# Key product of the channel mix in three half-precision products, expert weights split in place, and the routed blocks written out

**Trace summary.** The page is one execution under the profiler, slowest core; times in us unless marked ns, Lnnn a source line. Parts: engine busy times, 40 slices in busy tenths (PEclk is TensorE's granted clock), DMA queues, the critical chain, the costliest instruction groups (busy, mean ns, idle before and its releaser), DMA issues. The chain is left out here.

```text
span 643.7 us, 12939 instructions
## 1 busy us (share of the span) xinstructions
PE 590.7 (92%) x3909; PEld 457.2 (71%) x3910; DVE 421.7 (66%) x821; ACT 378.8 (59%) x646; POOL 180.2 (28%) x257
## 2 busy tenths in 40 slices
PE   6799889999999999999989887997999999999992
PEld 2477668888888888888978675854666665666661
DVE  3553697888889788878898797642545444545440
ACT  4796989978688877885984655321323333333320
POOL 3212343221633116310252012301232223322232
PEclk8999999999999999999999998998999999999996
DMA  6999622461254424384559969639877777777862
GB/s 216 400 413 391 262 80 63 132 178 37 85 156 156 152 83 146 132 299 148 188 197 308 347 221 310 216 83 169 121 121 118 111 120 113 119 119 119 121 104 38
DMA packets 126017, 110.93 MB, mean 172 GB/s; under 512 B 95504, under 2 KB 108688, under 8 KB 125584
## 3 DMA queue, kind: packets, MB, share of 16 engines
q1 hardware_dynamic: 118816, 100.85, 54.7%
q0 software_dynamic: 7152, 9.44, 9.0%
HBM read 45.19 MB, written 45.09 MB: 140 GB/s over the span
## 5 line engine op out<-in xcount | busy, mean ns | idle before, releaser
L1223 PE MATMUL psum<-xs,Ws 128*128 128x256 f16 x960 | 114.4, 275 | 8.6 <-DMA xs<-xrow 6.9
L1223 PEld LDWEIGHTS psum<-xs,Ws 128*128 128x128 f16 x960 | 94.4, 99 | 23.1 <-issue 4.8
L482 POOL DMA_INDIRECT out<-m_y,m_to x39 | 60.6, 1555 | 167.7 <-DMA out<-m_y,m_to 126.8
L1257 PE MATMUL psum<-W,m_x 128*128 x234 | 80.7, 345 | 7.8 <-issue 7.4
L1258 PE MATMUL psum<-W,m_x 128*128 x234 | 80.6, 345 | 0.0
L1259 PE MATMUL psum<-W,m_x 128*128 x234 | 80.4, 344 | 0.0
L1025 DVE TENSOR_TENSOR m_h<-m_sg,psum 128x512 f32<-128x512 f32 x39 | 26.8, 688 | 60.6 <-PE psum L1259 58.5
L1115 PE MATMUL psum<-c_mk_,aw_c 128*128 128x256 f32 x256 | 60.5, 382 | 1.6 <-DVE g_h L993 0.8
L671 ACT ACTIVATE m_sg<-psum 128x512 f32<-128x512 f32 x39 | 23.3, 597 | 62.6 <-PE psum L1259 62.6
L1257 PE MATMUL psum<-W,m_hT 128*128 x195 | 54.3, 279 | 5.9 <-DMA m_hT<-m_parts 5.9
L1122 PE MATMUL psum<-aw_c,c_st_ 128*128 128x256 f32 x256 | 58.0, 380 | 0.7 <-ACT c_st_ L581 0.7
(11 more groups left out here) (215 smaller groups left out, 1233.8 us busy)
## 6 DMA issues: line engine op xcount, KB each, us to landing
raw<-expert_w SPq DMA_DIRECT2D x40, 480.0 KB, 4.2
rows<-zeros SPq DMA_DIRECT2D x32, 544.0 KB, 11.2
pairs<-pair SPq DMA_DIRECT2D x32, 480.0 KB, 4.8
W<-pairs SPq DMA_DIRECT2D x7, 1920.0 KB, 11.0
xin<-x SPq DMA_DIRECT2D x8, 256.0 KB, 3.4
xres<-x SPq DMA_DIRECT2D x8, 256.0 KB, 3.4
ctxin<-ctx SPq DMA_DIRECT2D x8, 256.0 KB, 3.2
out<-x SPq DMA_DIRECT2D x8, 256.0 KB, 3.2
```

The costliest lines, as they stand in the source:

```text
L482: g.indirect_dma_start(out=out, out_offset=bass.IndirectOffsetOnAxis(ap=M["to"][at6][:], axis=0), in_=M["y"][at6 % 3][:], in_offset=None, ...
L1223: last = pe.matmul(ps[:, m * TOK:(m + 1) * TOK], Ws[:, s, part, at:at + P], x_part[c], start=(c == 0 and part == 0 and x_part is high), st ...
L1257: pe.matmul(ps, x_of(0, c), w_of(0, c), start=(c == 0), stop=False)
```

**Starting point.**

- median of three runs: 644.8 us
- the profiled execution, its span: 645.49 us, 643.7 us
- TensorE (PE) busy: 590.7 us, 92%
- VectorE (DVE) busy: 421.7 us, 66%
- ScalarE (ACT) busy: 378.8 us, 59%
- GpSimd (POOL) busy: 180.2 us, 28%
- moved by DMA: 110.93 MB
- pieces of weights stored, and loaded back: 32 x 480 KB, 7 x 1920 KB and the last expert

**Computes.**

```python
def _L0_attn_ref(x, ...):
    h = _layer_norm(x, ln1_g, ln1_b); hh = _time_shift(h)
    k = (h * tm_mk + hh * (1 - tm_mk)) @ Wk.T        # v and r in the same way
    wkv = _wkv_run(k, v, tm_first, tm_decay)
    x = x + jax.nn.sigmoid(r) * wkv @ Wo.T
    h = _layer_norm(x, ln2_g, ln2_b); hh = _time_shift(h)
    kk = (h * cm_mk + hh * (1 - cm_mk)) @ Wkey.T     # the key product, 256 -> 1024
    kv = jax.nn.silu(kk) @ Wval.T
    sr = jax.nn.sigmoid((h * cm_mr + hh * (1 - cm_mr)) @ Wcr.T)
    return x + sr * kv
...
x = x + _L0_attn_ref(_layernorm(x), ...)
x = x + _L0_xattn_ref(..., _layernorm(x), ctx)       # a scan over the tokens
x = x + _L0_ffn_ref(_layernorm(x), ...)              # top 2 of 8 experts, and 2 shared experts
```

**Change tried.** Five things are changed together.

- The key product runs as three half-precision products. The weight is split once (key_high, key_low), the mixed activation in every item (c_khigh, c_klow).
- The mixes keep one normalised, scaled tensor h and one difference d, and form `d * share + late h` for each mix on VectorE; before, ScalarE wrote two scaled copies for each mix and VectorE added them.
- The weight pieces are split straight into their final place. The first 28 of 40 go once their place is free, the last 12 during the first routed blocks, with the shared experts' weights' place as a landing buffer. The trip through memory is gone.
- TensorE's routed blocks are all written out; ScalarE and SyncE write out six more.
- The order lists, the banks (BANK) and the WARM products are new.

```diff
+AT_START = GROUPS_FROM + UNROLL
-WARM = dict(t_turn={0: 26, 1: 8, 3: 11}, t_k={0: 6, 1: 7}, t_v={3: 9}, t_o={0: 3, 1: 2}, e_g0={6: 14}, down={0: 8})
+WARM = dict(t_turn={0: 24}, t_k={0: 7, 2: 4}, t_o={0: 6, 1: 8}, c_turn={0: 14}, c_cr={0: 7, 1: 4}, d_yT={7: 7}, e_down0={7: 5}, down={0: 9, 1: 8, 2: 9})
...
-            def store_pair(j):
-                def step(p):
-                    if p >= E_S:
-                        sp.wait_ge(S["p_lo"][j], p + 1)
-                        at = (p - E_S) * EXPERT_COLS + j * SPLIT
-                        sp.dma_start(pairs_dram[:, :, at:at + SPLIT], pair[j % 2][:]).then_inc(S["pair_out"][j], 16)
...
+            def load_raw(n):
+                if n < EARLY_PIECES:
+                    after(sp, S["p_lo"], n - 1)
+                    sp.dma_start(raw_of(n), expert_w[n]).then_inc(S["raw_in"][n % 2], 16)
+                else:
+                    sp.wait_ge(S["p_lo"], n - PIECES + 1)
+                    sp.wait_ge(S["e_down"], ITEMS * E_STEPS)
+                    sp.dma_start(raw_of(n), expert_w[n]).then_inc(S["late_in"][n % PIECES], 16)
...
-            def parts(now, late, src, name, ready):
-                m = MIXES.index(name)
+            def turned_h(h, src, ln, ready):
                 for c in range(HC):
-                    piece = src[:, c * TOK:(c + 1) * TOK].rearrange("p (n t) -> p n t", n=NS)
-                    act_fn(now[:, c, :].rearrange("p (n t) -> p n t", n=NS), piece, ACT.Identity, bias=mixes[:, 2, m, c:c + 1], scale=mixes[:, 1, m, c:c + 1])
-                    last = act_fn(late[:, c, :, 1:T1], piece, ACT.Identity, bias=mixes[:, 4, m, c:c + 1], scale=mixes[:, 3, m, c:c + 1])
+                    last = act_fn(h[:, c, :, 1:T1], src[:, c * TOK:(c + 1) * TOK].rearrange("p (n t) -> p n t", n=NS), ACT.Identity,
+                                  bias=V[ln + "_b"][c], scale=V[ln + "_g"][c])
                 last.then_inc(ready, 1)
...
+            def c_khigh(i):
+                act.wait_ge(S["c_mixk"], i + 1)
+                after(act, S["c_kk"], i, 4)
+                act_fn(C["kparts"][:, 0], C["mixk"][:], ACT.Identity).then_inc(S["c_khigh"], 1)
...
+            def p_hi(n):
+                if n < EARLY_PIECES:
+                    act.wait_ge(S["raw_in"][n % 2], 16 * (n // 2) + 16)
+                else:
+                    act.wait_ge(S["late_in"][n % PIECES], 16 * ((n - EARLY_PIECES) // PIECES) + 16)
+                e = n // PIECES - E_S
+                if 0 <= e < over_t:
+                    act.wait_ge(S["t_x1"], ITEMS)
+                elif over_t <= e < over_c:
+                    act.wait_ge(S["c_x2"], ITEMS)
+                elif e >= over_c:
+                    act.wait_ge(S["d_xf"], ITEMS)
+                    act.wait_ge(S["d_x3"], ITEMS)
+                act_fn(split_of(n, 0), raw_of(n), ACT.Identity).then_inc(S["p_hi"], 1)
...
+            for b in range(AT_START):
                 silu(b, b % 2)
                 h_high(b, b % 2)
-            with act.Fori(0, GROUPS) as group:
+                for n in range(EARLY_PIECES + 2 * b, min(EARLY_PIECES + 2 * b + 2, ALL_PIECES)):
+                    p_hi(n)
+            with act.Fori(1, GROUPS) as group:
...
-            def mix(now, late, ready):
-                v.tensor_tensor(now[:].rearrange("p c (n t) -> p (c n) t", n=NS), now[:].rearrange("p c (n t) -> p (c n) t", n=NS),
-                                late[:, :, :, 0:T].rearrange("p c n t -> p (c n) t"), ALU.add).then_inc(ready, 1)
+            def step_of_h(d, h, ready):
+                v.tensor_tensor(d[:].rearrange("p c n t -> p (c n) t"), h[:, :, :, 1:T1].rearrange("p c n t -> p (c n) t"),
+                                h[:, :, :, 0:T].rearrange("p c n t -> p (c n) t"), ALU.subtract).then_inc(ready, 1)
+
+            def mix(dst, d, h, share, ready):
+                for c in range(HC):
+                    last = v.scalar_tensor_tensor(dst[:, c, :].rearrange("p (n t) -> p n t", n=NS), d[:, c], V[share][c], h[:, c, :, 0:T], ALU.mult, ALU.add)
+                last.then_inc(ready, 1)
+
+            def p_lo(n):
+                dve.wait_ge(S["p_hi"], n + 1)
+                v.tensor_tensor(split_of(n, 1), raw_of(n), split_of(n, 0), ALU.subtract).then_inc(S["p_lo"], 1)
...
             def c_kk(j):
                 def step(i):
-                    pe.wait_ge(S["weights_in"][1], 16)
-                    pe.wait_ge(S["c_mixk"], i + 1)
-                    project(take_bank(f"c_kk{j}", i, "c_s", i * 4 + j + 1), Wkey, C["mixk"], S["c_kk"], (2 * j, 2 * j + 1))
+                    ps = take_bank(f"c_kk{j}", i, "c_s", i * 4 + j + 1)
+                    pe.wait_ge(S["key_low"], HC)
+                    keep_clock(ps, f"c_kk{j}", i)
+                    pe.wait_ge(S["c_klow"], i + 1)
+                    for m, o in enumerate((2 * j, 2 * j + 1)):
+                        for c in range(HC):
+                            for part, x_part in ((0, 0), (0, 1), (1, 0)):
+                                last = pe.matmul(ps[:, m * TOK:(m + 1) * TOK], Wkey[:, part, c, o * P:(o + 1) * P], C["kparts"][:, x_part, c],
+                                                 start=(c == 0 and part == 0 and x_part == 0), stop=(c == HC - 1 and part == 1))
+                    last.then_inc(S["c_kk"], 1)
                 return step
...
+                pe.wait_ge(S["p_lo"], e * PIECES + (E_S + 1) * PIECES)
...
+            def entries_of(b):
+                return [b + 1] if b + 1 < BLOCKS else []
...
-            late = (LAST_EXPERT_FROM - GROUPS_FROM) // UNROLL
-            with pe.Fori(0, late) as group:
-                group_of_blocks(group)
-            pe.wait_ge(S["b_weights"][1], 16 * GROUPS_FROM)
-            with pe.Fori(late, GROUPS - 1) as group:
-                group_of_blocks(group)
-            for b, w in zip(range(BLOCKS - 2, BLOCKS), group_of_blocks(GROUPS - 1)):
-                down(b, b % 2, w)
+            w = dict(enumerate(w))
+            for b in range(GROUPS_FROM, BLOCKS):
+                w |= dict(zip(entries_of(b), gate_up(b, b % 2, w[b], entries_of(b))))
+                down(b - 2, b % 2, w.pop(b - 2))
+            for b in range(BLOCKS - 2, BLOCKS):
+                down(b, b % 2, w[b])
```

More of the change, by code:

```diff
@@ L52 @@
 GROUPS = BLOCKS // UNROLL
[L53 to L63 removed]
+EARLY = E_S + 5
@@ L73 @@
     e_g e_u e_silu e_h e_hi e_lo e_down e_base base_out
-    b_sum b_to b_gu b_silu b_h b_hhi b_hlo b_down b_y acc_out""".split()
-PER_PIECE = "raw_in p_hi p_lo pair_out".split()
+    p_hi p_lo b_sum b_to b_gu b_silu b_h b_hhi b_hlo b_down b_y acc_out""".split()
 def build(nc, x, ctx, vecs, attn_w, expert_w, router_w, out):
@@ L146, in build @@
             raw = [sb(staging, f"raw{j}", [P, SPLIT]) for j in range(2)]
-            pair = [sb(staging, f"pair{j}", [P, 2, SPLIT], F16) for j in range(2)]
+            D0 = dict(dl=sb(staging, "d_dlt", [P, 2, SEQS, T]), kT=sb(staging, "d_kTt", seqs1), w_row=sb(staging, "d_w_row", seqs1))
             staged = before_staging - nc.sbuf_bytes_remaining
@@ L217, in build, with raw_of, split_of @@
         E_STEPS = len(CHUNKS) // 2
-        MIXES = ["tm_mk", "tm_mv", "tm_mr", "cm_mk", "cm_mr"]
+        late_raw = [Ws[:].bitcast(F32).rearrange("p s a n -> p (s a n)")[:, j * SPLIT:(j + 1) * SPLIT] for j in range(PIECES)]
+        def raw_of(n):
+            return raw[n % 2][:] if n < EARLY_PIECES else late_raw[n % PIECES]
+        def split_of(n, part):
+            p, j = divmod(n, PIECES)
+            return Ws[:, p, part, j * SPLIT:(j + 1) * SPLIT] if p < E_S else W[:, p - E_S, part, j * SPLIT:(j + 1) * SPLIT]
         def after(eng, sem, i, per=1):
@@ L337, in first_x @@
                 sp.wait_ge(S["zeroed"], 16 * E_R * ROUTES)
-                for j in range(PIECES):
-                    sp.wait_ge(S["p_lo"][j], E_ALL)
-                    sp.wait_ge(S["pair_out"][j], 16 * E_R)
+                sp.wait_ge(S["p_lo"], EARLY_PIECES)
+                sp.wait_ge(S["d_xf"], ITEMS)
+                sp.wait_ge(S["d_x3"], ITEMS)
                 load_x(0, 0)
                 load_x(1, 1)
-            load_consts(); load_raw(1)(0); load_x_item(0); load_router(); load_attention(0); load_raw(3)(0); load_x_item(1)
@@ L366, in _ @@
-            load_raw(2)(9); store_pair(0)(9); store_base(6); store_pair(3)(9); store_pair(2)(9); first_x(); store_base(7)
-            for b in range(GROUPS_FROM):
+            load_x_item(0); load_consts(); load_ctx(0); load_attention(0); load_raw(0); load_router(); load_attention(1)
+            load_raw(1); load_attention(2); zero_rows(7)(0); zero_rows(1)(0); zero_rows(0)(0); zero_rows(3)(0)
+            zero_rows(2)(0); zero_rows(5)(0); zero_rows(4)(0); zero_rows(6)(0); load_x_item(1); load_residual_x(0)
@@ new lines, in _ @@
+            load_raw(13); turn_shared_x(5); load_raw(14); load_raw(15); load_raw(16); load_raw(17); load_ctx(7)
+            load_raw(18); load_raw(19); store_base(4); load_raw(20); load_raw(21); turn_shared_x(6); load_raw(22)
```

(120 more changed lines are left out.)

343 lines of the change are left out of this document (149 added, 194 removed).

**Estimate beforehand.** TensorE, busy 92% of the span, was taken to bound the kernel. 644.8 - 14.7 (key product) - 6 (written-out blocks) - 5 (round trip) + 3 (late pieces) = about 622 us; predicted 621 us, range 607 to 633 us.

**Outcome.** The edit cost 1.2% of the run time.

The changed kernel takes 653.75 us (median of four runs, 651.39 to 656.66) against 644.9 us for the kernel before: 1.0125 times as long, with a 95% interval of 1.0089 to 1.0160. The profiled execution, the shortest of the four (651.39 us), has a span of 649.6 us; that of the kernel before had 643.7 us.

The account below looks back on a forecast made before the run.

Parts of the forecast that it names:

- two smaller terms: Routed blocks written out, 6 us taken back; split weights' round trip through memory gone, 5 us taken back.
- The key product saves 14.7 us of TensorE: Key product on TensorE: 128 float32 products, 60.5 us, become three half-precision products each, 45.8 us: 14.7 us less.
- Written-out blocks give back 6 of the 7.4 us: Routed blocks: writing them out removes the loop's ends, 7.4 us of TensorE issue waits in 8 stops; 6 us back.
- Without the round trip of the weights through memory: Split weights: 31 MB of 110.9 MB goes; of TensorE's 6.9 us wait for the turned shared input, 5 us back.
- VectorE has room: ScalarE and VectorE: both have room for the added splits and mix work, since fewer weight pieces are split early.
- The late pieces cost 3 us: First routed blocks: the last 12 pieces, split two per block, may delay the chain to the down product: 3 us.
- The prediction's strongest case against itself: Six routed blocks: two pieces in series between gate and down product, 4.3 us each, 26 us; about 647 us.

**Why the prediction was wrong.**

The forecast was a gain of 23 us, and the kernel became 8.85 us slower. **The main cause: the new order of the lists, with the zero fills in SyncE's list, lets TensorE stand idle for 27.9 us of the first 100 us, against 15.1 us before, which eats the work that the key product saves; the second cause is that the weight pieces split during the routed blocks cost some 6 to 7 us.** With the start reordered and the last 16 of the 32 zero fills put one at a time between later loads, the changed kernel took 646.23 us, level with the kernel before; with the late pieces left out as well, so that three experts' weights are missing, it took 639.1 us, 0.991 times the kernel before. The start was worth 7.7 us, the late pieces 7.4 us, both together 14.8 us. Not all is accounted for: 11.1 us won by the key product, 0.3 and 0.8 us by two smaller terms, and 7.7 and 7.4 us lost make a kernel 3 us slower, an estimate from these runs and rows; the other 6 us stay open. TensorE's idle time at the start, still 20.4 us with the reordered start, may be part of them, which was not tried.

- *The key product saves 14.7 us of TensorE, and all of it is on the engine that sets the end.* The work went as forecast and a little more: 60.5 us became 43.6 us, and putting the product back into float32 in the changed kernel cost 11.1 us. The step that failed is the one from TensorE's work to the end of the kernel: it took the rest of the first stage to stay as it was, and gave the new lists no price at all, without a reason. The first product of the routed blocks came at 425.0 us, against 423.7 us before. Of the eight items, which run interleaved, the lists put item 0's key product ahead of the time mix of item 1 on TensorE, item 2's statistics behind item 0's scan on VectorE, and all 32 zero fills ahead of the input of item 2, where ten stood before. Item 2 then ends its time mix at 98 us and not at 78 us. That the saving depends on the lists is shown from the other side too: with the key product alone put into the kernel before, in its old lists, TensorE waited 19.5 us for the split activation and the kernel took 663.67 us, 17.7 us more. A float32 product takes 0.473 us and a half-precision one of the same shape 0.119 us, a quarter. The Trainium skill, page FP8 and Floating Point Precision, section TensorE Precision Notes, says that a true float32 product takes four passes of the array; the trace agrees in this ratio.
- *A load waits for what was issued ahead of it.* The order of the loads is in the diff, and the prediction gave it no term. A weight piece issued at 43.8 us landed after 15.2 us and the input of item 2, issued at 54.7 us, after 14.1 us, while pieces land after 4.2 us as a rule; from 40 to 62 us the queues moved 413 GB/s, most of it fills. Neither makes the most of the hole: the piece held its part of the chain by less than 1 us, and with the input moved ahead of most of the fills its statistics started at 66 us instead of 68.8 us and TensorE waited 7.3 instead of 10.0 us for item 2. The rest is the order of the engines' lists. The Trainium skill, page DMA: Bandwidth & Descriptors, section Two DMAs through the same engine are not ordered, says that within one queue of one DMA engine descriptors start in order, though they need not end so; these late landings agree with the first half, and no run here shows the second. Moving fills in groups of eight only moved the stall to the next load that was due: once to a weight piece (11.3 us of ScalarE at a stretch, 662.6 us in all), once, with the start reordered, to the input of item 5 (6.6 us of VectorE, 650.89 us, 8.2 us above the kernel before). With the same reordered lists and the last 16 fills issued singly the kernel was 1.2 us above it, so the way in which these fills are issued is worth 7 us there. Single fills in the lists as changed were not tried, so what the reordering is worth without them stays open.
- *Written-out blocks give back 6 of the 7.4 us that TensorE stops on issue.* Wrong: the changed kernel has 7.1 us of such stops, in 8 as before. The term took them for the loop's ends, and they go on without a loop. What they are made of was not tried.
- *Without the round trip of the weights through memory, TensorE waits 5 us less for the turned shared input.* The wait went from 6.9 to 0.1 us, but its place was taken: from 350 to 424 us TensorE waited 4.7 us for the low half of the gate from VectorE, which is busy for 61.4 of these 74 us, against 55.1 us before. TensorE's idle time there is 9.9 us against 10.7 us. The mechanism was right and the gain was not, since another wait stood right behind; that VectorE has room, as the prediction took it, did not hold here.
- *The late pieces cost 3 us.* Right in kind, too small: leaving them out took 7.4 us off the kernel, and 200.6 us from first to last add became 196.2 us. The trace shows one way: TensorE waits 4.5 us for pieces not yet split. That their 480 KB loads also slow the blocks' own transfers was not tried by itself. The prediction's strongest case against itself named these pieces, with 26 us; its total of about 647 us is nearer to the measured time, but not for its reason.

A theory of my own for the blocks fell as well. Since 37 of 39 adds to the output waited for the add before to land, the chain of adds looked like what sets the pitch; with the adds spread over three targets these waits vanished and the adds still took 200.5 us from first to last. What is left open besides: how much of the 15.1 us of idle time at the start of the kernel before could be won, and what forming the mixes from a single difference is worth alone; neither was tried.

**What to carry to other kernels.**

Work taken off the busiest engine is worth its time only where that engine stays fed. So when a change also brings new order lists, read the lists for the first few items step by step and price the fill of the pipeline by itself, before adding up savings. Put long runs of fills or stores with no hurry into the queue one at a time behind loads that are due, because an engine that works its list in order stands still behind one late load. A chain of waits in the profile shows what came last, not what sets the pace: take the wait away before believing it.

**What the runs showed of the hardware that had not been expected.**

In the changed kernel TensorE stood idle from 61.8 to 77.8 us but for 1.1 us of transposes. Its granted clock fell to half (1.2 GHz) at 64.1 us and rose at 81.2 us, 3.4 us after the work had begun again, so the hole cost more than its idle time: four warm-up products took 1.7 us at 78.9 us and 1.0 us at 83.4 us. With the start reordered and the fills one at a time the half clock there lasted from 63.3 to 70.1 us. With the reordered start and the last fills in groups of eight, a wait of 3.4 us near 136 us was followed by half clock from 136.7 to 140.1 us.

Writing out 36 blocks that had been a loop left TensorE's stops on issue as they were: 8 stops and 7.1 us against 8 stops and 7.4 us.
